# Order of fill work within the twelve inverse steps of a delta-rule attention kernel

**Profiler page.** One profiled execution on the slowest core, in us unless ns is written; L12 is line 12 of the kernel. 1 busy time (PEld: TensorE's weight loads), 2 busy tenths in 40 slices (PEclk: granted clock), 3 DMA queues, 4 the chain that ended last, 5 costly groups with the idle time before them and its releaser, 6 DMA issues. The chain is left out here.

```text
span 3974.2 us, 76858 instructions
## 1 busy us (share of the span) xinstructions
PE 3665.3 (92%) x29348; PEld 3025.6 (76%) x29348; DVE 2319.6 (58%) x4155; ACT 2069.1 (52%) x5168; POOL 2330.8 (59%) x2899
## 2 busy tenths in 40 slices
PE   5995699999999999999999999999999999997798
PEld 4884487777777877777778777777777777776587
DVE  4654366666666666666666666666666666664464
ACT  3432355555555555555555555555555555553243
POOL 2102567676767676767676767676767676763110
PEclk8997899999999999999999999999999999998899
DMA  4323100000000000000000000000000000001521
GB/s 166 97 33 68 50 23 23 22 24 23 23 22 23 23 23 23 23 22 24 23 23 23 24 23 23 23 24 22 23 23 23 23 21 23 20 17 38 176 54 33
DMA packets 142395, 140.46 MB, mean 35 GB/s; under 512 B 84176, under 2 KB 115152, under 8 KB 140880
## 3 DMA queue, kind: packets, MB, share of 16 engines
q1 hardware_dynamic: 136992, 120.16, 10.3%
q0 software_dynamic: 4464, 14.36, 1.0%
q10 hardware_dynamic: 576, 1.03, 0.1%
HBM read 109.11 MB, written 26.21 MB: 34 GB/s over the span
## 5 line engine op out<-in xcount | busy, mean ns | idle before, releaser
L1869 ACT ACTIVATE at_t<-at_inv 128x512 f16<-128x512 f32 x768 | 460.6, 600 | 621.2 <-PE at_inv L1678 621.2
L2054 DVE TENSOR_TENSOR at_pm<-at_prod,at_cst 128x512 f16<-128x512 f32 x768 | 526.0, 685 | 149.1 <-PE at_prod L1462 140.8
L1462 PE MATMUL at_proj<-x_hi,at_w_hi 128*128 128x512 f32 x1024 | 438.8, 429 | 16.0 <-POOL at_w_lo L2128 16.0
L1462 PE MATMUL at_proj<-x_lo,at_w_hi 128*128 128x512 f32 x1024 | 422.3, 412 | 0.0
L1462 PE MATMUL at_proj<-x_hi,at_w_lo 128*128 128x512 f32 x1024 | 416.1, 406 | 0.0
L1676 PEld LDWEIGHTS at_inv<-at_pm,at_t 128*128 128x128 f16 x3072 | 199.8, 97 | 264.8 <-DVE at_pm L2054 188.5
L1676 PE MATMUL at_inv<-at_pm,at_t 128*128 128x64 f16 x3072 | 290.6, 195 | 106.3 <-DVE at_pm L2054 91.8
L1462 PE MATMUL at_prod<-at_t,at_nlhi 128*128 128x128 f16 x3584 | 367.6, 219 | 7.1 <-DVE at_cv_z L2095 2.2
L2027 DVE TENSOR_TENSOR resid<-at_misc,resid 128x512 f32<-128x512 f32 x256 | 177.0, 691 | 278.1 <-PE at_misc L1462 278.1
L1462 PE MATMUL at_proj<-at_w_hi,x_hi 128*128 128x256 f32 x1024 | 314.6, 307 | 21.1 <-DVE at_cv_k L1979 21.1
L2213 POOL TENSOR_TENSOR at_gt_lo<-at_cst,at_gates 128x512 fp32r<-128x512 f32 x256 | 261.7, 1043 | 116.1 <-PE at_misc L1462 116.0
(11 more groups left out here) (291 smaller groups left out, 10821.4 us busy)
## 6 DMA issues: line engine op xcount, KB each, us to landing
at_gb<-decays SPq DMA_DIRECT2D x64, 512.0 KB, 3.7
at_e<-w_qkvz SPq DMA_DIRECT2D x32, 512.0 KB, 3.6
ffn_weights<-ffn_w SPq DMA_DIRECT2D x1, 11776.0 KB, 36.2
ffn_w<-ffn_weights POOLq DMA_DIRECT2D x4, 2688.0 KB, 23.7
at_gb<-w_qkvz SPq DMA_DIRECT2D x16, 512.0 KB, 3.7
at_gb<-w_out SPq DMA_DIRECT2D x16, 512.0 KB, 3.6
f_xnext<-x_in SPq DMA_DIRECT2D x4, 1024.0 KB, 5.1
f_xres<-x_res SPq DMA_DIRECT2D x4, 1024.0 KB, 5.3
```

Source lines behind the costliest of these rows:

```text
L1462: return nc.tensor.matmul(out, lhsT, rhs, start=start, stop=stop)
L1869: own["a_t"].up(A(grown(t16[:, s % R].rearrange("p a t -> p (a t)"), s // R), grown(psT[s % R], s // R), ACT.Copy))
L2054: own["d_p"].up(V.tensor_tensor(pm[:, g].rearrange("p (c t) -> p c t", c=CH), psP[:].rearrange("p (c t) -> p c t", c=CH), mask.unsqueeze(1 ...
```

**Old kernel.**

- median of three runs: 3975.63 us
- profiled execution: 3976.0 us
- its span: 3974.2 us
- mean granted TensorE clock: 0.979 of full speed
- TensorE matmul busy: 3665.3 us (92%)
- VectorE busy: 2319.6 us (58%)
- ScalarE busy: 2069.1 us (52%)
- GpSimd busy: 2330.8 us (59%)

**Task.**

```python
qkvz = (x @ W_qkvz).reshape(b, s, 16, 2 * 128 + 2 * 2 * 128)   # 16 key heads, 2 value heads each
q, k, v = split(silu(causal_conv4(q | k | v)))
q = rms_norm(q) / 128 ; k = rms_norm(k) / sqrt(128)
beta = sigmoid(b) ; g = -exp(A_log) * softplus(a + dt_bias)
for t in tokens:                                   # state S per value head, 128 x 128
    S = S * exp(g_t)
    delta = (v_t - k_t @ S) * beta_t
    S = S + outer(k_t, delta)
    o_t = q_t @ S
y = (silu(z) * rms_norm(o) * norm_w) @ W_out       # summed over the 32 value heads
x = x + y
```

**Modification.** It moves work between steps and adds or removes none. On TensorE the first transfer of level 0 of the second head goes ahead of the query matmuls in step 2; the first half of the gate projection runs from step 3 to 7 in place of 2 to 6; the output products run in steps 7 to 10 in place of 8 to 11; the second half of the gate projection runs from step 10 to 13 in place of step 7 and 9 to 13. On VectorE the two `qk` products stand in steps 3 and 4, the query convolution's taps in steps 7, 8 and 9 (before: two in step 4, one in step 5), the output additions in steps 7 to 10. On ScalarE the tanh of the query stands in step 9 (before 7) and that of Z0 in step 9 (before 11).

```diff
@@ -1615,25 +1615,26 @@
                 def gates_in(u, first, end):
                     return lambda: gate_part(u, first, end)
 
+                if has_delta:
+                    fill[2].append(lambda: level_0(j, 1))
                 if has_prep:
                     fill[2].append(parts(Q_U, 9, 12))
                 if has_delta:
-                    fill[2] += [lambda: level_0(j, 1), gates_in(Z0_U, 0, 4)]
-                    fill[3].append(gates_in(Z0_U, 4, 10))
-                    fill[4].append(gates_in(Z0_U, 10, 18))
-                    fill[5].append(gates_in(Z0_U, 18, 21))
-                    fill[6].append(gates_in(Z0_U, 21, 24))
-                    fill[7].append(gates_in(Z1_U, 0, 8))
-                    for s in range(3):
-                        fill[9 + s].append(gates_in(Z1_U, 8 + 2 * s, 10 + 2 * s))
+                    fill[3].append(gates_in(Z0_U, 0, 7))
+                    fill[4].append(gates_in(Z0_U, 7, 14))
+                    fill[5].append(gates_in(Z0_U, 14, 17))
+                    fill[6].append(gates_in(Z0_U, 17, 19))
+                    fill[7].append(gates_in(Z0_U, 19, 24))
                 if behind:
                     for h in range(R):
                         fill[5 + h].append(lambda h=h: turn_gated(h, j - 1))
                     for c in range(WPROD):
-                        fill[8 + c].append(lambda c=c: out_product(c, j - 1))
+                        fill[7 + c].append(lambda c=c: out_product(c, j - 1))
                 if has_delta:
-                    fill[12].append(gates_in(Z1_U, 14, 19))
-                    fill[13].append(gates_in(Z1_U, 19, 24))
+                    fill[10].append(gates_in(Z1_U, 0, 4))
+                    fill[11].append(gates_in(Z1_U, 4, 12))
+                    fill[12].append(gates_in(Z1_U, 12, 16))
+                    fill[13].append(gates_in(Z1_U, 16, 24))
                 if has_prep:
                     fill[12].append(turn_k)
                     fill[14].append(parts(V0_U, 0, 4))
@@ -1894,9 +1895,9 @@
                     for h in range(R):
                         steps[4 + h].append(lambda h=h: gated(j - 1, h))
                 if has_prep:
-                    steps[7].append(lambda: tanh(Q_U))
+                    steps[9].append(lambda: tanh(Q_U))
                 if has_delta:
-                    steps[11].append(lambda: tanh_z(Z0_U))
+                    steps[9].append(lambda: tanh_z(Z0_U))
                 if has_prep:
                     steps[12].append(square_k)
                     steps[14].append(square_q)
@@ -2030,21 +2031,20 @@
                 if has_prep and has_delta:
                     steps[2].append(lambda: conv(K_U, (3,)))
                 if has_delta:
-                    steps[3] += [lambda: qk(0), lambda: qk(1)]
+                    for h in range(R):
+                        steps[3 + h].append(lambda h=h: qk(h))
+                if has_prep and not has_delta:
+                    steps[3].append(lambda: conv(K_U, (1, 2, 3)))
+                if behind:
+                    for h in range(R):
+                        steps[5 + h].append(lambda h=h: low(h, j - 1))
+                    for c in range(WPROD):
+                        steps[7 + c].append(lambda c=c: out_add(c, j - 1))
                 if has_prep:
-                    if not has_delta:
-                        steps[3].append(lambda: conv(K_U, (1, 2, 3)))
-                    steps[4].append(lambda: conv(Q_U, (1, 2)))
-                if behind:
-                    steps[5].append(lambda: low(0, j - 1))
-                if has_prep:
-                    steps[5].append(lambda: conv(Q_U, (3,)))
-                if behind:
-                    steps[6].append(lambda: low(1, j - 1))
-                    for c in range(WPROD):
-                        steps[8 + c].append(lambda c=c: out_add(c, j - 1))
+                    for i in range(3):
+                        steps[7 + i].append(lambda i=i: conv(Q_U, (i + 1,)))
                 if has_delta:
-                    steps[12].append(lambda: silu_z(Z0_U))
+                    steps[11].append(lambda: silu_z(Z0_U))
 
                 for s in range(R, STEPS):
                     if has_delta:
```

**Forecast.** A step cannot be shorter than the round from product to mask to update, 1.42 us, so even spreading counts. Gains 2.4 less 1.9 give 0.5 to 0.6 us in about 63 units, some 35 us: 3940 us, range 3895 to 3983.

**After the run.**

| | before | after |
|---|---|---|
| median, 9 runs each | 3976.44 us (3974.7 to 3978.16) | 3964.98 us (3959.02 to 3968.05) |
| profiled execution | 3976.0 us, span 3974.2 us | 3968.05 us, span 3966.3 us |
| mean granted TensorE clock | 0.979 | 0.977 |
| TensorE matmul busy | 3665.3 us | 3621.5 us |

A forecast was written before the change was run, and what follows sets the result against it.

The forecast's parts named there:

- The copy of level 0 comes about 0.75 us earlier: Step 2: with the transfer ahead of the three query matmuls, the copy that releases step 3 comes about 0.75 us earlier.
- Without the query taps, steps 4 and 5 come near the minimum: Steps 4 and 5: without two taps (1.53 us) holding up step 5's mask, both near 1.42 us, about 0.6 us more.
- both terms: The earlier level 0 copy, about 0.75 us, and steps 4 and 5 without the query taps, about 0.6 us.
- The first output product follows the last low part directly: Step 7: the first output product starts right after the last low part (before: 2026.34 to 2027.43), a gain of 1.1 us.
- The products stay 2.44 us apart, and the taps fit beside them: Output products: still 2.44 us apart, one bank going through the addition each time; the taps just fit beside it.
- the way in which the time was to end slower: Steps 8 to 10: tap and addition make masks late, product steps grow 0.3 us, unit 0.4 us, 4000 us; slower 0.15.
- 1.9 us back behind the last product's place: After the last output product: one more step (1.42 us) and four gate matmuls (about 0.47 us) cost 1.9 us.

**Why the prediction was right in kind and wrong in size.**

The forecast was 3940 us, as 0.5 to 0.6 us per unit gained; measured were 3964.98 us, 0.17 us per unit. A unit has twelve inverse steps, 2 to 13; "products" below are the four output products that TensorE puts into one PSUM bank and VectorE adds to the residual, and "taps" are the query convolution on VectorE.

The main cause of the small gain: what each unit wins up to its first output product, 2.15 us, it gives back almost whole behind it, 1.90 us up to step 14 and 0.07 us at its end. Transposes, gated copies, low parts, output products and additions take turns in one PSUM bank, and the products stay 2.45 us apart whenever they start. Starting them one step earlier therefore leaves one step more behind them (1.47 us), and the gate matmuls that are gone from the gaps between them come on top (step 10 with four of them behind the last product is 0.48 us longer than a product step before).

Runs of parts of the change bear this out. Moving only the start of the unit (level 0 transfer first, gate matmuls out of step 2) made the kernel 32.6 us faster, from 3977.59 to 3945.0 us, and so 20 us faster than the whole change. All the rest of the change without that start made it 40.9 us slower, 4018.49 us. The two do not add up to the 11.5 us of the whole, because the start was worth 53.5 us with the rest in place: there the four gate matmuls that leave step 2 cost nothing in steps 3, 4 and 7, while alone they cost 0.24 us per unit at the end of the unit.

Point by point:

- **The copy of level 0 comes about 0.75 us earlier.** Right: step 2 fell by 0.76 us.
- **Without the query taps, steps 4 and 5 come near the minimum and give 0.6 us more before the bank's chain takes over.** This is the step that failed, a term that was mis-sized: 0.37 us came of it in place of 0.6. The steps did fall to 1.42 us each, but the first transposes, which open the chain, stand in step 5, so only the 0.37 us won in step 4 (1.79 to 1.42) come ahead of them. Before, they started 6.65 us after the start of step 2 (2015.18), at 2021.83 (timeline of TensorE before):

```profile
2021.83 0.60 PE L1528 MATMUL at_misc<-at_cst,at_cv_z 128*128 128x128 f32 x4
```

 After, they start at 2064.57, 5.50 us behind the start at 2059.07: 1.15 us earlier where 1.35 was forecast for both terms. The 0.76 us that step 5 gained lie behind that point and turned into waits. From one low part to the next the chain takes its 2.35 us in both kernels, 2023.24 to 2025.59 before (the first of them is the row below, of VectorE) and 2065.99 to 2068.34 after, whatever TensorE could do meanwhile:

```profile
2023.24 0.75 DVE L2021 SCALAR_TENSOR_TENSOR at_gt_lo<-at_misc,at_nw,at_gt_hi 128x512 fp32r<-128x512 f32 x1 [0.18 <-ACT at_gt_hi L1883]
```

- **The first output product follows the last low part directly, which gives 1.1 us.** Nearly right: the low part ends at 2069.09, the product starts at 2069.14, and from the first transposes to the first product it is 4.57 us where it was 5.60, so 1.03 us. Together the products started 2.15 us earlier (mean 10.11 against 12.26 us), not 2.4.
- **The products stay 2.44 us apart, and the taps fit beside them.** Right: steps 8 and 9 are 2.44 and 2.45 us. In a run of the whole change with the taps back in steps 4 and 5 (3996.47 us) they were 2.45 and 2.44 us, so the way in which the time was to end slower did not occur.
- **1.9 us back behind the last product's place.** Right: from the first output product to step 14 it is 13.92 us in the mean after and 12.02 before. Part of that is empty time: TensorE waits 0.31 us for the addition in each of three gaps which held two gate matmuls before. With the taps back in steps 4 and 5 and six gate matmuls put into the gaps, step 10 fell from 2.92 to 2.45 us, step 11 grew by 0.07 us and steps 8 and 9 kept their length; the kernel took 3971.98 us and not 3996.47.
- **Not seen: the end of one unit in four.** Where GpSimd splits the next gate weights, it first waits for the last gate matmul, and its work for the scale of the key, which the next transposes need, comes behind that. Eight gate matmuls in step 13 instead of five bring that matmul closer to the end of the step. Before, on TensorE, the last gate matmul, the product of step 14 and the transposes of the normalised key:

```profile
2038.80 0.28 PE L1462 MATMUL at_proj<-at_w_lo,x_hi 128*128 128x256 f32 x1
2039.47 0.22 PE L1462 MATMUL at_prod<-at_t,at_nlhi 128*128 128x128 f16 x1
2044.12 0.66 PE L1568 MATMUL at_misc<-at_cst,at_kn 128*128 128x128 f32 x4
```

 and GpSimd behind it, the split and the last operation of the key's scale:

```profile
2039.22 0.61 POOL L2127 CAST at_w_hi<-at_gb 128x512 fp32r<-128x512 f32 x1 [2.07 <-PE at_proj L1462]
2042.69 0.20 POOL L2221 TENSOR_TENSOR at_scale<-at_rr,at_cst 128x4 f32<-128x4 f32 x1
```

 After, the same rows of TensorE, where the last gate matmul is 0.36 us ahead of step 14 and no longer 0.67, and a wait of 0.41 us stands ahead of the transposes:

```profile
2032.49 0.28 PE L1462 MATMUL at_proj<-at_w_lo,x_hi 128*128 128x256 f32 x1
2032.85 0.22 PE L1462 MATMUL at_prod<-at_t,at_nlhi 128*128 128x128 f16 x1
2037.83 0.66 PE L1568 MATMUL at_misc<-at_cst,at_kn 128*128 128x128 f32 x4 [0.41 <-ACT at_kn L1839]
```

 and of GpSimd:

```profile
2032.91 0.61 POOL L2127 CAST at_w_hi<-at_gb 128x512 fp32r<-128x512 f32 x1 [2.08 <-PE at_proj L1462]
2036.39 0.20 POOL L2221 TENSOR_TENSOR at_scale<-at_rr,at_cst 128x4 f32<-128x4 f32 x1
```

 These units lose 0.29 us behind step 13 (26.20 against 25.91 us), 0.07 us per unit. All four kernels of the experiments also have eight gate matmuls in step 13 and the same 26.20 us; this cause was read from the traces and not taken away by itself.

So the sum per unit is 2.15 - 1.90 - 0.07 = 0.18 us in place of 2.4 - 1.9 = 0.5. The difference of two near equal terms was small from the start: a quarter of a microsecond in the first took half of it, the overlooked wait another seventh. Another 0.18 us lost would have turned the sign, so that the direction came out right is in part luck.

**What to carry to other kernels.**

Where several engines take turns in one buffer, time gained ahead of that chain counts only up to the link that opens it; here gains behind it became waits, so place each gain against that link before adding it. Work that filled the gaps of this chain was free there and cost nearly its full length behind it: check for each matmul that moves out of a gap where it lands. Try the parts of a change alone, too: here one part alone, the start of the unit, gave the fastest kernel measured, 3945.0 us. When a forecast is the difference of two large terms, an error of a tenth in one of them can be half of the result, as here.

**What was not expected of the hardware.**

In the kernel with all of the change but the query convolution, which stood in steps 4 and 5 as before, TensorE waits 1.28 us for a mask in step 5, and in nine of its 58 units step 7 then took 3.8 to 4.1 us in place of 2.6. The wait was no longer there than in the units without such a step. The granted clock tells the two apart; in one of the nine, for the stretch that holds step 6's wait, the one after it and the next (busy us, instructions, granted clock):

```profile
core 0: us, PE busy (x) PEld busy (x) DVE busy (x) ACT busy (x) POOL busy (x), PEclk, DMA share, GB/s
1082.00:1083.20 1.20, 0.66 (x10) 0.43 (x9) 0.99 (x2) 0.78 (x2) 1.12 (x2) 1.00 0.00 0
1083.20:1086.60 3.40, 3.40 (x22) 3.01 (x20) 1.35 (x2) 0.69 (x2) 3.40 (x4) 0.52 0.00 0
1086.60:1095.00 8.40, 7.47 (x64) 5.45 (x63) 4.22 (x7) 2.80 (x5) 5.64 (x7) 0.99 0.18 64
```

The 0.52 of the middle stretch is, within the stretch's edges, the lower level, 1.2 of 2.4 GHz. The output products of that unit show both levels: 0.63 us each and 0.43 us apart, then 0.40 us:

```profile
1085.26 0.63 PE L1462 MATMUL at_misc<-at_wo_lo,at_gt_hi 128*128 128x512 f32 x1
1085.69 0.63 PE L1462 MATMUL at_misc<-at_wo_hi,at_gt_lo 128*128 128x512 f32 x1
1086.88 0.40 PE L1462 MATMUL at_misc<-at_wo_hi,at_gt_lo 128*128 128x512 f32 x1
```

The Trainium skill, "TensorE: Matmul & The Clock Gate", section "Wait — 56ns, not 53.3ns?", has 426.7 ns from start to start for 512 columns at the lower level; the trace agrees, with 0.43 us. Before the drop, TensorE had gone through the step of 2.76 us with its wait of 1.28 us, and then one of 1.91 us with a wait of 0.54 us for a mask. These drops cost about 14 us of that run's profiled time (58 units of 24.55 us for steps 2 to 13 in the mean, 24.31 in the median); the kernel that also had gate matmuls in the gaps between the output products had eight of them, the one with all of the change but its start three, and the kernels before and after and the one with the start alone none of that size. Why some units drop and others with the same steps do not was not found.
